# The three projections of the rotated pair at steps 19, 25 and 31 instead of 21, 23 and 27

## The diff under test

The table of side jobs has the three projections at other steps. The fourth operation of `rotate`, which needs the third projection, moves from behind unit 2 to behind unit 3 in GpSimd's program.

```diff
-SIDE = {21: ("turn", ROT), 23: ("turn", TURN), 27: ("turn", LATENT), 49: ("turned_query", 0)}
+SIDE = {19: ("turn", ROT), 25: ("turn", TURN), 31: ("turn", LATENT), 49: ("turned_query", 0)}
...
                     if unit == 2:
-                        for step in range(4):
+                        for step in range(3):
                             rotate(step)
                     if unit == 3:
+                        rotate(3)
                         for step in range(4):
                             split_turned(step)
```

## What the kernel has to compute

```python
query = heads(ct_q @ Wu_q_w + Wu_q_b) + heads(_rope(ct_q @ Wq_r_w + Wq_r_b, cos, sin))
key   = heads(ct_kv @ Wu_k_w + Wu_k_b) + heads(_rope(x @ Wk_r_w + Wk_r_b, cos, sin))
value = heads(ct_kv @ Wu_v_w + Wu_v_b)
attn  = softmax(einsum('bhqd,bhkd->bhqk', query, key) / scale)
out   = einsum('bhqk,bhkd->bhqd', attn, value) @ Wo_w + Wo_b
x = layernorm(x + out)                      # ct_q, ct_kv: x projected to 64 columns
x = layernorm(x + quantised_linear(x))      # blocks of 32, six-bit grid
```

## Where the time went without the edit

| | |
|---|---|
| Time, median of 3 (lowest to highest) | 124.74 us (124.28 to 125.03) |
| The profiled execution: its time, its span | 124.95 us, 123.2 us (slowest core; the others from 121.8) |
| TensorE busy | 112.8 us (92%) |
| VectorE busy | 103.4 us (84%), 75.0 us of it in the 64 reductions L960 at 1217 ns |
| Idle before L960, ended by L596 | 5.0 us |
| ScalarE busy | 89.2 us (72%) |
| GpSimd busy | 40.9 us (33%) |

### Profiler output for the unedited kernel

The page is one execution under the profiler, slowest core; times in us unless marked ns, Lnnn a source line. Parts: engine busy times, 40 slices in busy tenths (PEclk is TensorE's granted clock), DMA queues, the critical chain, the costliest instruction groups (busy, mean ns, idle before and its releaser), DMA issues.

```text
span 123.2 us, 3117 instructions; the slowest of 8 cores (121.8 to 123.2 us)
## 1 busy us (share of the span) xinstructions
PE 112.8 (92%) x1148; PEld 49.5 (40%) x1149; DVE 103.4 (84%) x184; ACT 89.2 (72%) x179; POOL 40.9 (33%) x114
## 2 busy tenths in 40 slices
PE   6999998999899999999999999998998979999930
PEld 2376353567333334233333334433333434464520
DVE  4047788998799979899999899999999897759962
ACT  4036466451999899899999999999989999861030
POOL 7701905503225023885792502502740010100000
PEclk9999999999999999999999999999999999999995
DMA  4894432436587140000003220000000000000001
GB/s 103 187 261 139 131 88 77 135 102 174 177 221 196 46 109 11 0 0 5 0 0 58 73 69 0 5 0 0 5 3 0 5 0 0 5 0 0 3 0 43
DMA packets 4997, 7.49 MB, mean 61 GB/s; under 512 B 962, under 2 KB 3346, under 8 KB 4982
## 3 DMA queue, kind: packets, MB, share of 16 engines
q1 hardware_dynamic: 4982, 7.29, 22.3%
HBM read 5.75 MB, written 1.53 MB: 59 GB/s over the span
## 4 chain that ended last, share of the span: by engine, by line
PE 61%; ACT 18%; DVE 13%; issue 5%; DVEq 0%; ACTq 0%
PE ps L647 19%; ACT probs L857 12%; PE ps L630 11%; PE ps L596 10%; DVE pmax L960 4%; PE ps L440 4%; PE ps L491 3%; PE ps L459 3%; PE ps L550 2%; PE ps L543 2%; ACT outT L868 1%; PE ps L677 1%; PE ps L446 1%; ACT KS L826 1%; ACT k_wide L822 1%
## 5 line engine op out<-in xcount | busy, mean ns | idle before, releaser
L960 DVE TENSOR_REDUCE pmax<-ps 128x2 f32<-128x1024 f32 x64 | 75.0, 1217 | 5.4 <-PE ps L596 5.0
L857 ACT ACTIVATE probs<-ps 128x512 f32<-128x512 f32 x128 | 67.4, 608 | 3.0 <-PE ps L630 2.7
L647 PE MATMUL ps<-probs,VS 128*9 128x256 f32 x512 | 38.5, 381 | 2.0 <-ACT outT L868 2.0
L630 PE MATMUL ps<-QS,KS 51*128 51x256 bf16 x256 | 34.8, 272 | 1.2 <-ACT probs L857 0.6
L596 PE MATMUL ps<-KS,QS 51*128 51x512 bf16 x128 | 34.9, 383 | 0.5 <-ACT KS L826 0.2
L630 PEld LDWEIGHTS ps<-QS,KS 51*128 51x128 bf16 x256 | 13.8, 94 | 27.7 <-issue 10.5
L1221 POOL COPY QS<-mrows 3x64 bf16<-3x64 bf16 x52 | 11.9, 229 | 10.4 <-DVE mrows L974 7.8
L647 PEld LDWEIGHTS ps<-probs,VS 128*9 128x9 f32 x512 | 8.4, 88 | 15.9 <-ACT probs L857 10.1
L596 PEld LDWEIGHTS ps<-KS,QS 51*128 51x128 bf16 x128 | 10.1, 93 | 7.7 <-DVE pmax L960 3.8
L440 PE MATMUL ps<-warm 128*128 128x512 bf16 x37 | 10.7, 454 | 1.0 <-DVE warm L926 1.0
L1207 POOL TENSOR_TENSOR mparts<-negm,zeros 128x4 bf16<-128x4 f32 x7 | 1.5, 214 | 25.9 <-DVE negm L967 25.9
(11 more groups left out here) (142 smaller groups left out, 107.4 us busy)
## 6 DMA issues: line engine op xcount, KB each, us to landing
k_parts<-k_bf SPq DMA_DIRECT2D x8, 120.0 KB
KS<-k_parts SPq DMA_DIRECT2D x10, 96.0 KB
KS<-k_parts SPq DMA_DIRECT2D x10, 64.0 KB
late_sb<-w_late SPq DMA_DIRECT2D x1, 579.5 KB, 11.1
x_sb<-xT SPq DMA_DIRECT2D x2, 256.0 KB, 5.2
x_sb<-xT SPq DMA_DIRECT2D x1, 512.0 KB, 8.4
tab_sb<-tables SPq DMA_DIRECT2D x1, 512.0 KB, 5.1
KS<-k_parts SPq DMA_DIRECT2D x10, 32.0 KB
```

The source lines that it names most:

```text
L630: mm = pe.matmul(bank(b)[:, half * SQ:(half + 1) * SQ], KS[rows, unit, kb * P:(kb + 1) * P], QS[rows, unit, :], start=True, stop=True)
L647: mm = pe.matmul(ps[tile * QUAD:tile * QUAD + VW, PVB, 0:SQ], VS[:, 2 * pairs + half, 2 * unit + g, :], probs[:, j % PROBS, g, half * SQ:( ...
L857: act.activation(probs[:, j % PROBS, g, :], bank(b), ACT.Exp, scale=INV_TEMP).then_inc(ring_read, 1)
L960: dve.tensor_reduce(pmax[:, unit % 2, 2 * qt:2 * qt + 2, kc], ps[:, b:b + 2, :], AX.X, ALU.max).then_inc(r_used, 1)
```

## On the chip

Run time stayed within half a per cent, down by 0.2%.

The changed kernel takes 124.65 us (median of 20 runs, 124.27 to 124.83), the kernel before 124.86 us beside it (median of 20, 124.28 to 125.03). The ratio is 0.998, with a 95% interval of 0.9973 to 0.9988: a gain of 0.21 us, or 0.2%. The profiled execution's span is 123.0 us (123.2 before).

A forecast was written before the change was run, and what follows sets the result against it. VectorE was taken to set the pace, so its idle time counts: 1.42 us before, three lone jobs at 1.32 us less 0.2 us, so 1.1 us after, a gain of 0.3 us. Forecast 124.5 us, between 124.0 and 125.1.

The forecast's parts named there:

- VectorE sets the pace and the jobs cost what they make it idle: Where the change acts, VectorE reduces every 1.16 us; no work is removed, so only its idle time from three jobs counts.
- The jobs at 21 and 23 cost more because they stand two steps apart: Steps 21 and 23 before: together 0.98 us, as the second job comes before TensorE has made up its lag.
- The 0.25 us hidden in the next pair of reductions: Part of the 0.98 us for jobs 21 and 23: two reductions taking 2.59 us against 2.34.
- A job that stands alone costs 0.44 us, so the one at 19 will too: Afterwards all three moved jobs stand alone, at 0.44 us of VectorE idle time each, 1.32 us together.
- My measure, the job at 27: The job at step 27 before the change, taken to stand alone and cost 0.44 us.
- The turning of unit 2's maxima shelters the job at 25, by 0.2 us: At step 25 VectorE's turning operation of 0.30 us fills 0.2 us of the idle time the job causes.
- What I counted as nothing: The copy of a finished unit's output, falling together with the job at 31 instead of 23, was given no cost.
- The sum, 0.3 us: Idle time of VectorE from the three jobs: 1.42 us before, 1.1 us after, a gain of 0.3 us.
- GpSimd's longer queue behind unit 3 just fits: GpSimd gets 1.45 us more; unit 4's split comes 0.57 us later, ending about 67.2 us, before VectorE's turning at 67.49.

## Review

### Why the prediction was right in its time and wrong in its main step

I forecast 124.5 us, in 124.0 to 125.1, most likely within 0.5% of before. Measured were 124.65 us against 124.86 us before: faster by 0.21 us, 0.2%. The main cause of this gain is the move of the first projection from step 21 to step 19, and in it the slack that VectorE's turning of unit 1's maxima opens there. With the first job alone moved, the stretch from the negation of unit 1 to that of unit 4 was 29.88 us, as with the whole change (30.11 us before), and the kernel took 124.67 us. With that job at step 20 it was 30.08 us; with the job at 20 and the turning moved from behind step 17 to behind step 18, 29.88 us.

- **VectorE sets the pace and the jobs cost what they make it idle: held.** The stretch became shorter by 0.23 us, and the whole kernel by 0.21 us.
- **The jobs at 21 and 23 cost more because they stand two steps apart: failed.** I put 0.98 us on the pair, against 0.44 us for one that stands alone, so that 0.1 us of my 0.3 us was to come from pulling them apart. Pulled apart to 19 and 23, the second still cost 0.48 us (0.51 us before), and unit 3 was only 0.04 us shorter. The 0.25 us hidden in the next pair of reductions belongs to the first job alone: the second began at 44.05 us on TensorE, behind the fills of step 23. With its 0.17 us this makes 0.42 us for the first job, and a job at 20 cost 0.39 us. Step 22 issues both its fills first, which brings the reduction of step 22 forward and leaves the rest of the gap behind it.
- **A job that stands alone costs 0.44 us, so the one at 19 will too: failed.** It cost 0.19 us, and some 0.05 us in the pair behind. The end of reduction 17 releases TensorE into step 19, and the turning operation then holds VectorE for 0.22 us more. Before the change TensorE idled for 0.17 us at this place; the job now fills it. My measure, the job at 27, was not a lone one either: it too stands two steps behind a turning (that of unit 2), but TensorE was still 0.30 us behind from the job at 23 (0.06 us at step 19), which by these rows is what took the shelter away.
- **The turning of unit 2's maxima shelters the job at 25, by 0.2 us: failed in its outcome.** The job cost 0.51 us. What I counted as nothing is the reason: the wait of 0.34 us for the copy of unit 0's sums, in step 24, was hidden while the job stood at 23, and comes ahead of the job at 25. In two kernels that differ only in whether a job at 24 is issued behind or ahead of the product that waits, the gap was 0.84 us and 0.51 us, and the stretch 29.89 us and 29.56 us. For the job at 25 itself no run takes the wait away; that it pays the same price there is carried over from this pair.
- **The sum, 0.3 us: nearly right, by luck, from terms that were off both ways.** A unit without a job takes 9.53 us from negation to negation (unit 4 before the change). Against this the job at 19 cost 0.22 us (forecast 0.44), the one at 25 0.64 us (forecast 0.24) and the one at 31 0.43 us (forecast 0.44): 1.29 us in all, where I had 1.1. Before the change the job at 21 cost 0.42 us by this measure, and those at 23 and 27 together 1.10 us: 1.52 us, where I had 1.42. The difference is 0.23 us.
- **GpSimd's longer queue behind unit 3 just fits: held.** Unit 4's split ended at 66.89 us and the turning came at 67.32 us. I had forecast a split 0.57 us later; relative to the negation of unit 4 (64.97 us instead of 65.14 us) it came 0.42 us later. The margin I had worked out was luckier than it looked: I set the new split (67.2 us) against the old time of the turning (67.49 us), though my own gain of 0.3 us would have brought the turning forward to 67.2 us. Measured, 0.43 us were left. That the move is needed at all I didn't say: with the fourth operation left behind unit 2 the kernel took 125.07 us, as GpSimd waited 1.76 us for the projection of step 31 and VectorE 0.29 us for GpSimd.

How fast TensorE regains its lead between jobs is read from the traces only. After the change its steps 28 to 31 follow each other every 1.09 us (49.67 us to 52.94 us) and the reductions every 1.15 us, so a step gives back about 0.06 us, and a turning operation behind the gap another 0.22 us. The job at 31 cost 0.39 us six steps behind the one at 25, and 0.18 us seven steps behind the one at 24, with a turning operation between that came before the gap in one and after it in the other; by these figures most of the 0.21 us is the turning. No run takes the two apart, and none has a job at 27 without one at 23.

### What to carry to other kernels

When two engines run in lock step with a double buffer, the cheap place for extra work on the leading engine is where the other has extra work of its own after its release: look for a short idle time of the leader that ends with the follower (0.17 us here), and put the job in the step before it. The idle time is the sign that counts: behind an earlier job, from which the leader has not caught up, the same place gave no such saving (0.44 us against 0.19 us). A wait that a job happens to hide is part of that job's place: moved away, the wait comes back, and just ahead of another job it cost its full length here (0.33 us for a wait of 0.34 us). Before reading two neighbouring gaps as one hurting the other, ask whether the second had begun when the first opened.

### What the runs showed that I had not expected

Moving one operation of 0.30 us by one step on VectorE, without any change of work, was worth 0.19 us of the stretch (30.08 us against 29.89 us) and 0.2 us of the whole. The stretch between two fixed marks repeats within 0.02 us on all eight cores, while the spans of the same cores differ by 1.6 us, so differences of a few hundredths of a microsecond can be read from a single profile, if they are read between such marks. And the best of the kernels measured, with the second job at 24 ahead of the waiting product, took 124.27 us, a ratio of 0.995 to the kernel before, where the change itself has 0.998.
